# Four graph-attention layers on one core: layer 0's rounded blocks, its mask turns, and the row of weights in layers 2 and 3

## What was changed

In layer 0 three blocks of eight are rounded in place of two, in the order `ORDER0`; the buffers of the split blocks go from 4 and 2 to 6 and 3. The mask is held in two slots in place of four during layer 0. The turns come after the blocks at positions 0, 2, 3 and 5 of a part in place of 1, 3, 5 and 7. ScalarE's order is new: the last piece is squashed at the start of the next part, and `exp_w`, the diagonals and `normalise` stand at the ends of parts 0, 1 and 2. The sums of layer 0 come back to rows by transposes in place of products. In layers 2 and 3, from the second superblock on, the row of weights goes to a line of DRAM, comes back broadcast, and ScalarE copies it to PSUM; `spread_w` and the diagonals remain for the first.

```diff
-SPLITS0 = 4
-HALVES0 = 2
+SPLITS0 = 6
+HALVES0 = 3
+SLOTS0 = 2
+OCT = 8
+F8 = 5
+TURNED = [0, 2, 3, 5]
+ORDER0 = [0, 1, 5, 2, 3, 6, 4, 7]
-        mask = sb("mask", [P, PARTS, TILES * PCOLS], U8)
+        mask = sb("mask", [P, SLOTS0, TILES * PCOLS], U8)
+        mask_b = sb("mask_b", [P, PARTS - SLOTS0, TILES * PCOLS], U8)
             def keep_piece(s, m, t):
                 n = (s * PARTS + m) * TILES + t
                 act.wait_ge(piece_turned, n + 1)
+                if t == 0 and m >= SLOTS0:
+                    act.wait_ge(split0_made, split0_count(s, PS * (m - SLOTS0 + 1)))
+                    act.wait_ge(mask_saved[m - SLOTS0], 16 * (s + 1))
...
+                    squash_next(3, 1)
+                    high_weights0(s, m, 1)
+                    if m == 0 and not first:
+                        keep_sums(0, s - 1)
+                    keep_next(0)
+                    keep_next(1)
+                    high_weights0(s, m, 2)
+                    keep_next(2)
+                    keep_next(3)
+                    squash_next(1)
+                    high_weights0(s, m, 3)
+                    high_weights0(s, m, 4)
+                    squash_next(2)
+                    high_weights0(s, m, 5)
+                    if not end or not last:
+                        high_weights0(s if not end else s + 1, (m + 1) % PARTS, 0)
                     if m == 0 and not last:
-                        high_diag(0, s + 1)
...
+                        exp_w(s + 1)
+                    if m == 1 and not last:
+                        make_diag(0, s + 1)
+                    if m == 2 and not first:
                         normalise(0, s - 1)
...
-                    if c == 3 and not last:
-                        make_diag(l, s + 1)
+                    if not last and c in (3, 10, 18):
+                        {3: line_w, 10: lay_w, 18: copy_w}[c](l, s + 1)
...
+                            if 2 * c + b in TURNED and (not end or not last):
+                                turn_piece(s if not end else s + 1, (m + 1) % PARTS, TURNED.index(2 * c + b))
-                        if c < TILES and (not end or not last):
-                            turn_piece(s if not end else s + 1, (m + 1) % PARTS, c)
...
-                    last = pe.matmul(NAT[:, t, 0:VC], aggr[:, t * P:(t + 1) * P], Wnat[l][:, :],
-                                     start=t % 2 == 0, stop=True, skip_group_check=True)
+                    if l == 0:
+                        last = pe.transpose(NAT[:, t, 0:D], aggr[:, t * P:(t + 1) * P], ident[:, :])
+                    else:
+                        last = pe.matmul(NAT[:, t, 0:VC], aggr[:, t * P:(t + 1) * P], Wnat[l][:, :],
+                                         start=t % 2 == 0, stop=True, skip_group_check=True)
...
-                    if l > 1 and c == 6 and not last:
-                        spread_w(l, s + 1)
+            def line_w(l, s):
+                act.wait_ge(w_made, early_w(l) + (1 if isinstance(s, int) else 2))
+                with nc.allow_non_contiguous_dma(reason="512 numbers"):
+                    act.dma_start(w_line.rearrange("(t p) -> p t", p=P), wcol[:, bass.ds(TILES * s, TILES)])\
+                        .then_inc(w_lined, 16)
+            def lay_w(l, s):
+                n = line_count(l, s)
+                act.wait_ge(w_lined, 16 * n)
+                act.wait_ge(w_spread, w_count(l, s))
+                act.dma_start(w_rows[:, :], w_line.rearrange("(a w) -> a w", a=1).broadcast_to([P, W])).then_inc(w_laid, 16)
+            def copy_w(l, s):
+                act.wait_ge(w_laid, 16 * line_count(l, s))
+                nc.scalar.activation(w_sums(s), w_rows[:, :], ACT.Copy).then_inc(w_spread, 1)
```

More of the change, by code:

```diff
@@ L14 @@
 RING = 8
-SPLITS0 = 4
-HALVES0 = 2
+SPLITS0 = 6
[5 more added lines that the diff above has]
+ORDER0 = [0, 1, 5, 2, 3, 6, 4, 7]
 QB = 4
 QUADS = PB // QB
+OCTS = PB // OCT
+S8 = OCT - F8
+PF = OCTS * F8
+PS = OCTS * S8
+THIRDS = [0, 3, 6, 8, 10]
+SIXTHS = [0, 2, 4, 5, 6]
 LAYERS = 4
@@ L77, in gat4 @@
         arows = {l: sb(f"arows{l}", [P, 2, D], F32) for l in (1, 2, 3)}
-        Wnat = {l: sb(f"Wnat{l}", [P, VC], F32) for l in range(LAYERS)}
+        Wnat = {l: sb(f"Wnat{l}", [P, VC], F32) for l in range(1, LAYERS)}
         bias_rows = {1: sb("bias1", [P, D], F32), 2: sb("bias2", [P, D], F32)}
@@ L239, in gat4 @@
         diag_made = sem("diag_made")
+        w_lined = sem("w_lined")
+        w_laid = sem("w_laid")
         w_spread = sem("w_spread")
@@ L251, in gat4, with words_of, quads_of @@
         adj_v = adj.rearrange("(s p b) (m j) -> s b m p j", p=P, b=QB, m=PARTS)
-        words = mask[:, :, :].bitcast(I32)
+        def words_of(m):
+            return (mask[:, m, :] if m < SLOTS0 else mask_b[:, m - SLOTS0, :]).bitcast(I32)
+        def quads_of(l, m):
+            part = mask[:, m % SLOTS0, :] if l == 0 or m < SLOTS0 else mask_b[:, m - SLOTS0, :]
+            return part.rearrange("p (t c i b) -> p t c i b", t=TILES, c=QUADS, b=QB)
         turned = mask[:, :, :].rearrange("p m (t w) -> p m t w", t=TILES).bitcast(F32)
-        quads = mask[:, :, :].rearrange("p m (t c i b) -> p m t c i b", t=TILES, c=QUADS, b=QB)
         bytes32 = bytes_in[:, :, :].bitcast(F32)
@@ L286, in w_count, with line_count, diag_count, at0 @@
             return s_before[l] + s
-        def is_split0(c, b):
-            return b == 1 and c % 2 == 1
+        def line_count(l, s):
+            return (l - 2) * (S - 1) + s
+        def diag_count(l, s):
+            return s if l == 0 else S + l - 2
+        def at0(c, b):
+            n = 2 * c + b
+            return OCT * (n // OCT) + ORDER0[n % OCT]
+        def is_split0(k):
+            return k % OCT >= F8
         def full0_of(m, k):
-            return 3 * (m * QUADS + k // QB) + k % QB
+            return m * PF + k // OCT * F8 + k % OCT
         def full0_count(s, f):
-            return s * 3 * PARTS * QUADS + f
-        def split0_of(m, c):
-            return m * QUADS + c // 2
+            return s * PARTS * PF + f
+        def split0_of(m, k):
+            return m * PS + k // OCT * S8 + k % OCT - F8
         def split0_count(s, n):
-            return s * PARTS * QUADS + n
+            return s * PARTS * PS + n
+        def fulls_of(j):
+            return [OCT * (i // F8) + i % F8 for i in range(THIRDS[j], THIRDS[j + 1])]
         def split_count(l, s, c):
@@ L373, in load_part @@
                 if l == 1 and isinstance(s, int):
-                    sp.wait_ge(split0_made, split0_count(S - 1, QUADS * (m + 1)))
+                    if m < SLOTS0:
+                        sp.wait_ge(mask_saved[m + SLOTS0], 16 * S)
+                        sp.wait_ge(split0_made, split0_count(S - 1, PS * (m + SLOTS0 + 1)))
+                    else:
+                        sp.wait_ge(full0_free, RING + full0_count(S, 0))
                 elif l == 1 or (l == 2 and isinstance(s, int)):
@@ L462, in superblock0 @@
                 for m in range(PARTS):
-                    for j in range(QUADS):
-                        if first and j == QUADS - 1 and m + 1 < PARTS:
+                    for j in range(PS):
+                        if first and j == PS - 1 and m + 1 < PARTS:
                             low_values0(m + 1)
-                        low_weights0(s, QUADS * m + j)
-                        if m == 0 and j == QUADS - 1 and not last:
+                        low_weights0(s, PS * m + j)
+                        if m == 1 and j == 1 and not last:
                             low_w(s + 1, bass.ds(TILES * (s + 1), TILES))
-                        if m == 1 and j == QUADS - 1 and not first:
+                        if m == 1 and j == PS - 1 and not first:
                             norm(0, s - 1)
-                        if m == 2 and j == 1 and not first:
+                        if m == 3 and j == 1 and not first:
                             add_new(0, s - 1)
@@ L545, in keep_piece @@
                 act.wait_ge(piece_turned, n + 1)
[L546 to L550, removed]
+                if t == 0 and m >= SLOTS0:
+                    act.wait_ge(split0_made, split0_count(s, PS * (m - SLOTS0 + 1)))
+                    act.wait_ge(mask_saved[m - SLOTS0], 16 * (s + 1))
+                elif t == 0 and not (isinstance(s, int) and s == 0):
+                    act.wait_ge(split0_made, split0_count(s - 1, PS * (m + SLOTS0 + 1)))
+                    act.wait_ge(mask_saved[m + SLOTS0], 16 * s)
+                nc.scalar.activation(turned[:, m % SLOTS0, t, :], ps[:, 4 + t % 2, :], ACT.Copy)\
                     .then_inc(piece_kept, 1)
@@ L569, in high_values, with exp_w @@
                 nc.scalar.activation(to, raw[:, q % 2, :, :], ACT.Copy).then_inc(y_high_made, 1)
-            def high_diag(l, s):
[L573 to L584, removed]
+            def exp_w(s):
+                w = wcol[:, bass.ds(TILES * s, TILES)]
+                act.wait_ge(w_asked, s + 1)
+                act.sem_inc(act_waited, 1)
```

(69 more changed lines are left out.)

71 lines of the change are left out of this document (27 added, 44 removed).

## The computation

```python
h1 = h @ a[:d]
h2 = h @ a[d:]
e = jax.nn.leaky_relu(h1 + h2.T, negative_slope=0.01)
attention = jax.nn.softmax(jnp.where(adj > 0, e, NEG_BIG), axis=1)
x = _layernorm(x + attention @ h)
```

## Baseline

| what | value |
|---|---|
| time, median of 3 (lowest to highest) | 3222.48 us (3220.42 to 3222.97) |
| the profiled execution: its time / its span | 3221.13 us / 3219.3 us |
| busy over the span: PE, DVE, ACT, POOL | 98%, 94%, 51%, 57% |
| busy in 450 to 900 us (layer 0): PE, DVE, ACT, POOL | 450.00, 410.19, 354.36, 169.89 us |
| busy in 1800 to 2200 us (layer 2): PE, DVE, ACT, POOL | 400.00, 386.43, 186.43, 334.99 us |
| DMA share and rate, 450 to 900 us | 0.88, 350 GB/s |
| L1002, TensorE, the sums back to rows, 450 to 900 us | 56 records, 7.4 us |
| L587 and L595, ScalarE, one diagonal | 391 ns and 387 ns |
| L1298, VectorE, the weights of one block | 740 ns |

### Its profile

The page is one execution under the profiler, slowest core; times in us unless marked ns, Lnnn a source line. Parts: engine busy times, 40 slices in busy tenths (PEclk is TensorE's granted clock), DMA queues, the critical chain, the costliest instruction groups (busy, mean ns, idle before and its releaser), DMA issues.

```text
span 3219.3 us, 47171 instructions
## 1 busy us (share of the span) xinstructions
PE 3142.4 (98%) x11295; PEld 1982.9 (62%) x11295; DVE 3017.8 (94%) x6607; ACT 1654.6 (51%) x2796; POOL 1849.0 (57%) x1538
## 2 busy tenths in 40 slices
PE   6999999999997999999899999999999999999998
PEld 4555555555554788888566666666655565656655
DVE  7989999999987999999999999999999999999998
ACT  6778778778774300001644444444464444444543
POOL 2333333433433311121887888888788778788876
PEclk9999999999998999999999999999999999999999
DMA  8888988888984344444122222222222222222220
GB/s 319 358 344 344 361 350 339 356 355 337 359 353 176 125 150 153 145 145 152 71 85 83 97 85 94 85 81 85 86 80 82 85 81 85 81 98 81 91 79 32
DMA packets 87377, 559.24 MB, mean 174 GB/s; under 512 B 10384, under 2 KB 11536, under 8 KB 21776
## 3 DMA queue, kind: packets, MB, share of 16 engines
q1 hardware_dynamic: 75840, 541.10, 44.0%
q10 hardware_dynamic: 11472, 17.44, 1.5%
HBM read 474.62 MB, written 71.30 MB: 170 GB/s over the span
## 4 chain that ended last, share of the span: by engine, by line
PE 67%; POOL 12%; issue 11%; DVE 8%; ACT 2%; DMA 0%; POOLq 0%; DVEq 0%; ACTq 0%
PE ps L970 20%; PE ps L1027 14%; PE ps L1033 13%; POOL split_lo L433 11%; PE ps L964 4%; PE ps L1042 4%; PE ps L1013 3%; PE ps L1043 3%; PE ps L851 3%; DVE split L1298 3%; DVE full L1298 2%; PE ps L940 2%; PE ps L1002 1%; DVE bits_r L1295 1%; DVE Z L1102 1%
## 5 line engine op out<-in xcount | busy, mean ns | idle before, releaser
L433 POOL TENSOR_TENSOR split_lo<-split,split_hi 128x512 fp32r<-128x512 f32 x1024 | 1290.2, 1292 | 285.4 <-ACT split_hi L790 280.5
L1298 DVE SCALAR_TENSOR_TENSOR full<-ps,ccol,mask 128x512 f32<-128x512 f32 x1792 | 1294.1, 740 | 31.1 <-PE ps L890 4.7
L1033 PE MATMUL ps<-full,y_full 128*128 128x512 f32 x2048 | 1049.0, 594 | 6.4 <-DVE full L1298 6.4
L790 ACT ACTIVATE split_hi<-split 128x512 fp32r<-128x512 f32 x1024 | 618.8, 628 | 690.7 <-DVE split L1298 671.5
L1298 DVE SCALAR_TENSOR_TENSOR split<-ps,ccol,mask 128x512 f32<-128x512 f32 x1280 | 944.2, 738 | 0.0
L1013 PE MATMUL ps<-split_lo,y_split_r 128*128 128x512 f32 x1024 | 789.1, 771 | 3.1 <-POOL split_lo L433 3.1
L970 PE MATMUL ps<-full,y 128*128 128x512 f32 x1536 | 762.3, 593 | 2.4 <-DVE full L1298 2.4
L451 POOL TENSOR_TENSOR low<-split,high 128x512 fp32r<-128x512 f32 x256 | 327.0, 1277 | 564.3 <-ACT high L735 564.3
L1027 PE MATMUL ps<-bits_r,y_r 128*128 128x512 f32 x2048 | 473.1, 392 | 8.7 <-POOL y_r L441 5.3
L1033 PEld LDWEIGHTS ps<-full,y_full 128*128 128x128 f32 x2048 | 382.3, 189 | 96.5 <-DVE full L1298 7.1
L1027 PEld LDWEIGHTS ps<-bits_r,y_r 128*128 128x128 f32 x2048 | 384.5, 189 | 90.9 <-POOL y_r L441 9.4
(11 more groups left out here) (142 smaller groups left out, 2462.2 us busy)
## 6 DMA issues: line engine op xcount, KB each, us to landing
adj_in<-in_adj_dram SPq DMA_DIRECT2D x256, 1024.0 KB, 8.4
mask<-mask_scratch SPq DMA_DIRECT2D x192, 1024.0 KB, 4.8
mask_scratch<-mask SPq DMA_DIRECT2D x64, 1024.0 KB, 4.3
X<-Xnew ACTq DMA_DIRECT2D x48, 256.0 KB, 4.2
X<-in_x_dram SPq DMA_DIRECT2D x4, 1024.0 KB, 11.6
out_dram<-Xnew ACTq DMA_DIRECT2D x16, 256.0 KB, 2.0
arows<-in_L_gnn_a_dram ACTq DMA_DIRECT2D x1, 128.0 KB, 5.9
W<-in_L_gnn_W_fc_dram ACTq DMA_DIRECT2D x1, 64.0 KB, 9.8
```

Of the source, the lines that this page charges most:

```text
L433: nc.gpsimd.tensor_tensor(split_lo[:, c % RING, :], split[:, c % RING, :], split_hi[:, c % RING, :].bitcast(F32), ALU.subtract).then_inc(l ...
L790: nc.scalar.activation(split_hi[:, c % RING, :], split[:, c % RING, :], ACT.Copy)\
L1033: pe.matmul(to, y_full[:, c, :], full[:, c % RING, :], start=opens, stop=False, skip_group_check=True).then_inc(full_free, 1)
L1298: done = nc.vector.scalar_tensor_tensor(weights, rows.rearrange("p (t i) -> p t i", t=TILES), ccols[l % 2][:, bass.ds(PB * m + c * 2 + b, ...
```

## On the chip

New time over old: 1.0043, so close to no change.

The changed kernel takes 3236.28 us (median of five runs, 3233.97 to 3238.11), against 3222.48 us before: a ratio of 1.0043, with a 95% interval of 1.0029 to 1.0058. The profiled execution spans 3232.1 us, 12.8 us more than before.

A forecast was written before the change was run, and what follows sets the result against it. TensorE was taken to bound both changed stages. Layer 0, about 30 us saved less 28 us of stands, was put at 4 us gained, layers 2 and 3 at 14 us: 3204 us, between 3180 and 3226.

The forecast's parts named there:

- TensorE's saving: Layer 0: eight more rounded blocks save 1.4 us a superblock, four sum records some 0.5; about 30 us in all.
- The stand of TensorE on late keeps: Layer 0, parts 1 and 2: ScalarE about 3.1 us late, TensorE stands some 0.9 us each, 28 us in all.
- 4 us gained in layer 0: Layer 0 forecast as nearly even: about 30 us saved by TensorE against 28 us of its stands.
- The step that failed: Both changed stages: TensorE bounds, VectorE busy 91% and 97%; fewer TensorE passes shorten the time until another engine holds it up.
- Layers 2 and 3: 30 spreads of 0.46 us leave TensorE, 14 us; nearly all should arrive, VectorE needing 49.4 of a superblock's 51.2 us.
- The way to the other side: Layer 0: ScalarE's late keeps and roundings hold TensorE 1 us every part, 64 us against 44 saved: 3242 us; slower 0.13.

## Afterwards

### Why the prediction was wrong

Main cause of the slower time: in layer 0 TensorE no longer sets the pace alone. Its own work fell from 60.7 to 58.9 us a superblock, as a superblock of 58.9 us with the waits cut away shows, but the superblock grew to 62.7 us. VectorE and ScalarE hold each other and TensorE up: VectorE waits 3.55 us in each superblock for the normalise, which moved one part later, and its operations stand longer behind GpSimd's rests; ScalarE, which waits for VectorE's weights and has its exponential and diagonals to make, keeps pieces of the mask late, and TensorE stands for them. Asking for the normalised rows six blocks later, by moving VectorE's scores back in its own order and nothing else, brought 62.7 down to 61.0 us and the kernel from 3236.28 to 3213.68 us. Of the other 2.1 us, 1.5 went when GpSimd's rests were cut to an eighth as well (59.5 us), 1.1 when most of ScalarE's exponential and diagonals were left out instead (59.85 us), and all with both (58.9 us).

**TensorE's saving was right.** The prediction took 1.4 us a superblock off for eight more rounded blocks and 0.5 us for the sums by transposes, 60.6 to 58.7 us; 58.9 us was measured once nothing held TensorE.

**The stand of TensorE on late keeps was right in size and place.** Forecast was 1.8 us a superblock, because ScalarE comes late out of the exponential for part 1 and out of the diagonals for part 2; TensorE stood 13.7 us in a window of 480 us, or 7.65 superblocks, 1.8 us each; in one of them it was 0.51 us in part 1 and 1.19 us in part 2. That the size agrees is in part luck: with the scores asked for later and GpSimd's rests cut, and ScalarE's work left as it was, the stand fell to 2.7 us of the window, so much of it hung on VectorE and GpSimd, which the forecast left out.

**A slip in the sum:** 30 us saved less 28 us of stands are 2 us, where the prediction counts 4 us gained in layer 0. It moves the forecast by 2 us of the 32 that it missed.

**The step that failed** was the first: that VectorE, busy 91%, leaves the pace to TensorE. It put the price of the change on ScalarE alone, took VectorE's busy time of 91% of 60.6 us, 55.2 us a superblock, as fixed, and gave VectorE no new wait. After the change VectorE was busy 58.3 us, because two of its operations that read two tensors from SBUF, a score and the sum of mean and old row, went from 447 to 874 ns and from 345 to 662 ns, and it waited 24.8 us in that window, at seven places, for the normalise. That makes 58.3 + 3.2 us on average, nearly all of the 62.7. Nothing was worked out about where the normalise is asked for: at chunk 1 of part 3 in VectorE's order, which runs ahead of TensorE, so that the rows made at the end of part 2 come too late.

**VectorE behind GpSimd.** A score that began while GpSimd worked took 1.29 us and ended within 0.2 us of GpSimd's three rests; one begun in an idle moment took 0.27 us. The Trainium skill's page "SBUF — State Buffer", section "SBUF: two separate sides", says that VectorE and GpSimd take one pair of ports as an exclusive lock for a whole instruction, which also holds for a VectorE operation with two SBUF inputs against a GpSimd operation that reads SBUF. The trace agrees: of the operations compared, those on two SBUF tensors grew, those with an operand in PSUM kept their 341 and 744 ns, and with the rests cut to an eighth the two kinds of score took 316 and 306 ns and the sums with the mean 346. It is not the number of rests alone: with two blocks of eight rounded in the new order, 16 rests a superblock as before the change, the sums with the mean took 855 ns in place of 345. That it hangs on where the rests fall beside VectorE's operations fits this, and was not tried by itself. With the scores asked for later, one small operation on a single SBUF tensor (128 x 4) grew too, from 170 to 887 ns.

**The third rounded block was not the cost.** With two of eight rounded and all else changed, the kernel was as slow: 62.8 us a superblock, 3239.32 us. There the new order costs by TensorE standing on kept pieces: with the scores later as well it still took 62.3 us, with stands of 1.65 us, so that the normalise made only 0.5 us of it. By the rows of before, the third block takes an estimated 1.4 us off TensorE's work; with the later scores it took 1.3 us off the superblock (62.3 to 61.0), without them 0.1 us, since VectorE's wait takes it back.

**Layers 2 and 3 were right in kind and a little too small in size**: 14 us forecast, 17.7 us measured from the first copy of the sums in layer 2 to the last of all. Layer 2 gained 0.45 us a superblock, the 0.46 us of the two passes. Layer 3 gained 0.9: before, a superblock there took 51.57 us, 0.45 more than in layer 2, and VectorE's first operation of the ELU took 1505 ns; after, 624 ns. That this operation was held by GpSimd too, and that this is the other 0.4 us, is read from the trace and was not tried.

**The way to the other side** that the prediction named, ScalarE holding TensorE up by 1 us in every part (3242 us), came near the time measured by the wrong road: TensorE stood on kept pieces 1.8 us a superblock, not 4.

**Open:** the first copy of the sums came 8.9 us later than before, and 118 to 120 us after the start in every variant, so nothing tried here touches most of it; the prediction had no term for it. Up to that copy TensorE waited on kept pieces 8.0 us in place of 4.0, and on rounded blocks 9.1 in place of 7.2. Which part of the new order makes TensorE stand (the places of the turns, the two mask slots or ScalarE's order) is not parted: with the exponential, the diagonals and the normalise put back to their old places in the changed kernel, its engines wait for each other without end, so there is no time for it. Nor was GpSimd's part tried without the later scores, so the 1.7 and 2.1 us hold for this order of removal; the split of the 2.1 us between GpSimd's load and ScalarE's lateness stays open, as each cut alone also shortened the other's wait.

### What to carry to other kernels

When one engine is relieved by a few per cent, add up the next engine's full time a stage, with the waits that a new order gives it, and take its busy time as something that moves with other engines' load and order. When work moves later in an in-order engine, look for who asks for its result and where in its own order it asks; here a change of the place of the question gave back 22.6 us, without changing what is computed. A change of several parts is best read stage by stage: here +34 us in layer 0 and -21 us behind it stood side by side.

### What the runs showed of the hardware

Operations of VectorE that are held up beside GpSimd's show as longer busy time and not as a wait: from 0.27 to 1.29 us for the same 128 x 128 operation. So a line's mean can double while no wait is on the page. A switch of ScalarE's table took 1.28 us in the trace, and the next activation began some 0.02 us behind it (509.12 + 1.28 to 510.42 us). The 512 single numbers that go through DRAM to a row on all partitions cost little: the broadcast landed 5.6 us (median) after its issue. From 1700 to 3100 us ScalarE waited for the line five times, 14.5 us in all and 3.3 us at most, and apart from the turn between the two layers the superblocks there are alike to 0.1 us, with TensorE busy throughout (400 of 400 us from 1850 to 2250 us).
